# The ones of the first attention's softmax sum, issued right behind the values

## The chip, the cores and the metric

The kernel runs on one core of a Trainium2 chip. The metric is the device time of one execution in microseconds (us). Before the change it is 2966.24 us, the median of three runs (2964.18 to 2969.77).

## The reference

The program is two layers of attention and mixture of experts over x of shape (8, 512, 256), all in float32. Only the first attention matters here:

```
x = x + attention_a(layernorm(x));  x = x + experts(layernorm(x))
x = x + attention_b(layernorm(x));  x = x + experts(layernorm(x))

attention_a(h):            # 8 heads, batch 8, 512 positions
    c_q, c_kv = h @ W_DQ + b_DQ, h @ W_DKV + b_DKV          # latents of 32
    q = [c_q @ W_UQ + b_UQ, c_q @ W_QR + b_QR]              # 128 + 32 a head
    k = [c_kv @ W_UK + b_UK, h @ W_KR + b_KR]
    attn = softmax(q k' / sqrt(160));  o = attn @ (c_kv @ W_UV + b_UV)
    return o @ W_O + b_O
```

## The kernel before

The kernel is a sequence of stages, each a block in which every engine has its own program, with a barrier behind it: setup, latents, first attention (`heads_a`), a mixing stage, experts, and the same again for the second layer, then a collection. The change is in `heads_a`, in the program of TensorE.

`heads_a` goes over 64 heads (8 batches by 8 heads). Each engine's program is a software pipeline: in slot u, `item(d)` is the head that entered d slots ago, and each part of a slot works on a head of another age. `pipeline` writes 16 slots out, then a loop of three turns of 16 slots, then 16 slots more. So a slot works on several heads at once, and an engine issues its parts strictly in the order in which `slot` lists them.

The keys and queries of a head are kept in a folded form of about 100 rows, the values as the latent of 32 columns. For one head TensorE makes: the key stack (`key_stack`, L601, two instructions in the trace); four blocks of scores with the queries as rows (`scores`, L610, t = 0 to 3), from which VectorE takes the row maxima (`maximum`, L748); and one small matmul that turns the negated maxima, split into two parts by VectorE (`maximum_parts`, L752 and L754), into rows (`maximum_rows`, L617). ScalarE puts these rows below the queries (`maximum_placed`, L678), so that the next product comes out with the maximum already subtracted. In each slot TensorE also makes four transposed, shifted blocks of scores (`shifted`, L626, h = 0 to 3: one block of 128 keys for each of four heads). ScalarE exponentiates each (`exponential`, L686) into `pt`.

One slot later two groups of matmuls read these exponentials (`weighted`, L634). Both take four heads at once, each head in a column tile of 32 columns of the array (`tile_position=(0, h * DC)`), so that the four write to the four quarters of one PSUM bank. The first group multiplies by the 32 columns of values and accumulates in `p_o`; the second multiplies by 32 columns of ones and accumulates the softmax sums in `p_sum`. In the trace each group is eight MATMULs, since a float32 product is shown as two. Four slots accumulate; then ScalarE copies `p_o` and `p_sum` out (`copied`, L692 and L694). VectorE takes the reciprocals of the sums in four parts, one in each of four later slots (`reciprocals`, L731), and multiplies (`normalised`, L737).

The order of VectorE within a slot is: maxima 0 and 1, key parts (L743), maximum 2, reciprocal, maximum 3, the two instructions of the split, and in one slot of four the normalisation. That of ScalarE is: exponential 0, key copy (L673), the four placings, exponentials 1 and 2, in one slot of four the two copies, exponential 3.

The order is held by semaphores. Those which the change touches are: `scores(x, t)` waits until the maximum of t - 2 has been taken, as there are two banks of scores; `shifted(.., h)` waits for the exponential of h - 2 for the same reason; both groups wait for all four exponentials of the slot before; `maximum_rows` waits for the last instruction of the split, which belongs to the maxima of the slot before. The exponential of h = 0 waits for both groups of an earlier slot to have read `pt`, and SP's load of the next values (`vt`, once in eight slots) waits for the ones.

In the text below, "shifted 0" to "shifted 3" are the blocks h = 0 to 3 of a slot, "scores 0" and so on the blocks t, the third scores are t = 2 and the fourth t = 3, "values" and "ones" are the two groups.

Of the kernel before, what the change touches and what calls it, by code (L numbers as in the profile page):

```python
# [32 lines left out]
HA, DKA, DC, DR = 8, 128, 32, 32  # L33
# [25 lines left out]
def wait(eng, sem, value):  # L59

    if isinstance(value, int) and value <= 0:
        return
    eng.wait_ge(sem, value)
# [18 lines left out]
def pipeline(eng, items, ring, depth, slot):  # L82


    peel = -(-depth // ring)

    def turn_of_ring(turn, u, whole):
        def item(d):
            n = turn * ring + (u - d)
            if not whole and not 0 <= n < items:  # L90
                return None
            return Item(n, (u - d) % ring, turn + (u - d) // ring)

        slot(u, item)

    for turn in range(peel):
        for u in range(ring):
            turn_of_ring(turn, u, False)
    with eng.Fori(peel, items // ring) as turn:  # L99
        for u in range(ring):  # L100
            turn_of_ring(turn, u, True)
    for turn in range(items // ring, items // ring + peel):
        for u in range(ring):
            turn_of_ring(turn, u, False)
# [406 lines left out]
def heads_a(nc, C, T, L):  # L511
# [5 lines left out]
    with ExitStack() as stack:  # L517
# [16 lines left out]
        p_o, p_sum, p_k, p_m = (sp.ps(x, [P, S]) for x in ("p_o", "p_sum", "p_k", "p_m"))  # L534
# [13 lines left out]
        @block.gpsimd  # L548
        def _(eng):
            eng.memset(zeros[:], 0.0).then_inc(zeros_ready, 1)  # L550
            eng.wait_ge(zeros_ready, 1)
            eng.dma_start(T["ye"][SLOTS:SLOTS + 1, :], zeros[0:1, 0, :]).then_inc(zeros_stored, 16)
            with eng.Fori(0, E) as e:
                wait_apart(eng, C, exp_done, e * (NA // E) * QT)
                eng.dma_start(T["xe"].rearrange("(e i p) d -> e p i d", i=CT, p=P)[e], zeros[:]).then_inc(zeros_stored, 16)  # L555
            eng.wait_ge(zeros_stored, 16 * (E + 1))

        def four(x):

            return x.turn * (R // FOUR) + x.p // FOUR  # L560

        def stepped(item, u, first):

            step = (u - first) % FOUR
            return item(first + step), step
# [28 lines left out]
        @block.tensor  # L594
        def _(eng):
            def key_stack(x):
                c = x.p // HA
                if x.p % HA == 0:
                    eng.wait_ge(kk_loaded[c], (x.turn + 1) * 16)
                wait(eng, kst_ready, x.n)  # L600
                eng.matmul(p_k[:], C.gt[:, x.p % HA, :], kk[c][:], start=True, stop=True).then_inc(k_psum, 1)  # L601

            def scores(x, t):
                c = x.p // HA
                if t == 0:
                    eng.wait_ge(kst_ready, x.n + 1)
                    if x.p % HA == 0:
                        eng.wait_ge(cmb_loaded[c], (x.turn + 1) * 16)
                wait(eng, max_done, x.n * QT + (t - 1))
                eng.matmul(p_s[t % 2][:], cmb[c][:, t * P:(t + 1) * P], kst[x.p % RB][0:KS, :],  # L610
                           start=True, stop=True).then_inc(s_psum, 1)

            def maximum_rows(x):

                eng.wait_ge(mrow_ready, x.n + 1)
                wait(eng, m_ready, x.n * QT)
                eng.matmul(p_m[:, 0:P], mrow[x.p % RK][:].rearrange("p t r -> p (t r)"), C.identr[:],  # L617
                           start=True, stop=True).then_inc(m_psum, 1)

            def shifted(x, t, h):  # L620
                i = x.p % RB + h
                if t == 0:
                    eng.wait_ge(m_ready, (x.n + h + 1) * QT)
                    eng.wait_ge(cm_loaded[i], (x.turn * 2 + (x.p // RB + 1)) * 16)
                wait(eng, exp_done, four(x) * 16 + (t * FOUR + h - 1))
                eng.matmul(p_t[h % 2][:], kst[i][0:KST, t * P:(t + 1) * P], cm[i][:], start=True, stop=True).then_inc(t_psum, 1)  # L626

            def weighted(x, t, out, columns, copied, done):
                if t == 0:
                    eng.wait_ge(vt_loaded[x.p // HA], (x.turn + 1) * 16)  # L630
                    wait(eng, copied, four(x))
                eng.wait_ge(exp_done, four(x) * 16 + (t + 1) * FOUR)
                for h in range(FOUR):
                    ins = eng.matmul(out[h * DC:(h + 1) * DC, :], vt[x.p // HA][:, t, columns], pt[t % 2][:, h, :],  # L634
                                     start=(t == 0), stop=(t == QT - 1), tile_position=(0, h * DC))
                ins.then_inc(done, 1)

            def slot(u, item):
                to_shift, t = stepped(item, u, SHIFT)
                to_weigh, w = stepped(item, u, WEIGH)  # L640
                if x := item(0):
                    key_stack(x)
                if to_shift:
                    shifted(to_shift, t, 0)
                if x := item(1):
                    scores(x, 0)
                if x := item(2):
                    maximum_rows(x)
                if to_shift:
                    shifted(to_shift, t, 1)  # L650
                if x := item(1):
                    scores(x, 1)
                if to_weigh:
                    weighted(to_weigh, w, p_o, slice(0, DC), o_copied, values_done)
                if to_shift:
                    shifted(to_shift, t, 2)
                if x := item(1):
                    scores(x, 2)
                if to_weigh:
                    weighted(to_weigh, w, p_sum, slice(DC, 2 * DC), sums_ready, ones_done)  # L660
                if to_shift:
                    shifted(to_shift, t, 3)
                if x := item(1):
                    scores(x, 3)

            pipeline(eng, NA, R, NORM + FOUR - 1, slot)

        @block.scalar
# [1162 lines left out]
```

## Time and profile before

| what | value |
|---|---|
| median of three runs | 2966.24 us (2964.18 to 2969.77) |
| the profiled execution's own time | 2957.4 us |
| its span | 2955.6 us |
| TensorE (PE) busy in the span | 2391.2 us, 81% |
| VectorE (DVE) busy | 1681.2 us, 57% |
| ScalarE (ACT) busy | 1245.4 us, 42% |
| GpSimd (POOL) busy | 1277.8 us, 43% |

The shares are averages over stages with different limits, so a stage is read by its own windows. The first attention runs from about 120 to 493 us of the span. Matmul ends are modelled in the profile and overlap the next start; distances between starts are the safer measure. In a timeline, an entry in brackets is the idle time of the engine before the row, and what ended it; rows of the same kind that follow each other are merged, with their count.

### The profile page before, as it was taken

How to read it: one execution, taken by the hardware profiler on the slowest of the kernel's cores; microseconds unless marked ns; L12 is line 12 of the kernel's file. 1: busy time of each engine (PE TensorE's matmuls, PEld its weight loads, DVE VectorE, ACT ScalarE, POOL GpSimd, SP SyncE). 2: the span in 40 equal slices, each digit the busy share in tenths (PEclk: the TensorE clock that was granted, in tenths of full speed). 3: DMA queues.
4: the chain of work that ended last, by engine and by line, in shares of the span. 5: the costliest groups of instructions: out<-in, count | busy, mean ns of one | idle time of the engine just before them, and what ended most of it. 6: DMA issues, size and time to landing. Idle time of an engine off the chain costs nothing. (4 is left out here: it accounts for less than half of the span.)

```text
span 2955.6 us, 50034 instructions
## 1 busy us (share of the span) xinstructions
PE 2391.2 (81%) x15468; PEld 1790.7 (61%) x15468; DVE 1681.2 (57%) x3724; ACT 1245.4 (42%) x3020; POOL 1277.8 (43%) x1450
## 2 busy tenths in 40 slices
PE   4799997776699994399999999998898589999300
PEld 2333333454699994266666666665676489999300
DVE  4678885886344442466666666654467534444233
ACT  1377774121355552156555555665111145545100
POOL 0000000456455553445454544432154645555576
PEclk8799998897799997699999999999999789999655
DMA  3123331122455552111111111101333255555243
GB/s 92 41 94 113 110 103 68 77 89 82 155 191 171 177 187 100 44 37 48 37 52 37 41 44 36 34 23 56 113 128 114 81 171 188 173 174 171 90 121 108
DMA packets 177783, 293.36 MB, mean 99 GB/s; under 512 B 18588, under 2 KB 119903, under 8 KB 177624
## 3 DMA queue, kind: packets, MB, share of 16 engines
q1 hardware_dynamic: 136120, 161.54, 16.8%
q0 software_dynamic: 41504, 129.86, 12.9%
q8 instruction: 80, 1.31, 0.2%
q14 instruction: 79, 0.65, 0.1%
HBM read 153.60 MB, written 117.44 MB: 92 GB/s over the span
## 5 line engine op out<-in xcount | busy, mean ns | idle before, releaser
L1480 POOL TENSOR_SCALAR hb_pr<-hb_pr,hb_rec 128x128 f32<-128x128 f32 (+3 forms) x512 | 263.7, 535 | 378.1 <-DVE hb_rec L1707 377.2
L1636 ACT ACTIVATE hb_pr<-hb_p_s,hb_nmax 128x128 f32<-128x128 f32 (+3 forms) x512 | 265.5, 526 | 243.1 <-DVE hb_nmax L1703 243.1
L1703 DVE TENSOR_REDUCE hb_nmax<-hb_p_s 128x2 f32<-128x256 f32 (+3 forms) x256 | 203.2, 818 | 7.8 <-PE hb_p_s L1555 2.7
L1568 PE MATMUL hb_p_t<-k_ident,hb_pr 128*128 128x128 f32 x1280 | 180.4, 280 | 27.6 <-POOL hb_pr L1480 15.4
L748 DVE TENSOR_REDUCE ha_nmax<-ha_p_s 128x1 f32<-128x512 f32 x256 | 174.9, 690 | 46.5 <-PE ha_p_s L610 40.2
L1568 PEld LDWEIGHTS hb_p_t<-k_ident,hb_pr 128*128 128x128 f32 x1280 | 142.8, 142 | 68.8 <-issue 30.9
L686 ACT ACTIVATE ha_pt<-ha_p_t 128x512 f32<-128x512 f32 x256 | 146.5, 598 | 84.5 <-PE ha_p_t L626 82.5
L555 POOL DMA_DIRECT2D expert_in<-ha_zeros x32 | 28.1, 877 | 332.5 <-ACT ha_pt L686 321.8
L936 POOL DMA_INDIRECT expert_in<-mb_h,mb_index x128 | 126.6, 989 | 81.2 <-DVE mb_index L861 42.7
L936 POOL DMA_INDIRECT expert_in<-ma_h,ma_index x128 | 126.1, 985 | 79.4 <-DVE ma_index L861 40.8
L1489 POOL DMA_INDIRECT hb_rows<-expert_out,hb_index x128 | 131.6, 1028 | 63.9 <-issue 44.9
L1580 PE MATMUL hb_p_o<-hb_pt,hb_v 128*64 128x512 f32 (+3 forms) x1024 | 152.8, 440 | 0.8 <-ACT hb_pt L1654 0.8
L1328 POOL DMA_INDIRECT c_rows<-expert_out,c_index x128 | 130.5, 1020 | 46.7 <-issue 40.7
L626 PE MATMUL ha_p_t<-ha_cm,ha_kst 100*128 100x512 f32 x256 | 143.4, 562 | 3.5 <-ACT ha_pt L686 3.4
L1252 DVE TENSOR_TENSOR eb_hid<-eb_act,eb_p 128x320 f32<-128x320 f32 x128 | 62.2, 486 | 130.4 <-ACT eb_act L1202 130.3
L1252 DVE TENSOR_TENSOR ea_hid<-ea_act,ea_p 128x320 f32<-128x320 f32 x128 | 62.2, 486 | 129.9 <-ACT ea_act L1202 129.8
L1287 POOL TENSOR_TENSOR ea_w_lo<-ea_w,ea_w_hi 128x512 fp32r<-128x512 f32 (+1 forms) x64 | 123.1, 1924 | 11.7 <-POOL ea_w_hi L1285 11.7
L1287 POOL TENSOR_TENSOR eb_w_lo<-eb_w,eb_w_hi 128x512 fp32r<-128x512 f32 (+1 forms) x64 | 122.7, 1917 | 11.7 <-POOL eb_w_hi L1285 11.7
L626 PEld LDWEIGHTS ha_p_t<-ha_cm,ha_kst 100*128 100x128 f32 x256 | 48.6, 191 | 127.5 <-issue 62.1
L1351 DVE SCALAR_TENSOR_TENSOR k_x<-c_rows,c_weight,k_x 128x256 f32 (+1 forms) x128 | 53.5, 480 | 125.2 <-DMA c_rows<-expert_out,c_index 121.6
L1008 PE MATMUL mb_p_y<-mb_wo_t,mb_oT 128*128 128x256 f32 x512 | 120.8, 397 | 2.8 <-DMA mb_oT<-heads_b_out 2.8
L1133 PE MATMUL ea_p<-ea_xt_hi,ea_w_hi 128*128 128x320 f32 x512 | 120.2, 316 | 2.4 <-DVE ea_xt_lo L1263 2.4
(382 smaller groups left out, 6810.5 us busy)
## 6 DMA issues: line engine op xcount, KB each, us to landing
ea_w<-in_L_ffn_w SPq DMA_DIRECT2D x96, 256.0 KB
eb_w<-in_L_ffn_w SPq DMA_DIRECT2D x96, 256.0 KB
expert_in<-ha_zeros POOLq DMA_DIRECT2D x32, 640.0 KB
ea_xin<-expert_in SPq DMA_DIRECT2D x32, 640.0 KB
expert_out<-ea_y POOLq DMA_DIRECT2D x32, 640.0 KB, 4.1
eb_xin<-expert_in SPq DMA_DIRECT2D x32, 640.0 KB
expert_out<-eb_y POOLq DMA_DIRECT2D x32, 640.0 KB, 4.1
heads_b_out<-hb_o SPq DMA_DIRECT2D x64, 256.0 KB, 2.0
```

The source lines that it names most:

```text
L626: eng.matmul(p_t[h % 2][:], kst[i][0:KST, t * P:(t + 1) * P], cm[i][:], start=True, stop=True).then_inc(t_psum, 1)
L686: eng.activation(pt[t % 2][:, h, :], p_t[h % 2][:], ACT.Exp, scale=SCALE_A).then_inc(exp_done, 1)
L748: eng.tensor_reduce(nmax[x.p % RK][:, t:t + 1], p_s[t % 2][:], AX, ALU.max, negate=True).then_inc(max_done, 1)
L936: eng.indirect_dma_start(T["xe"], bass.IndirectOffsetOnAxis(ap=M.index[x.p][:, k * QT + t:k * QT + t + 1], axis=0), h2[x.p][:, t, :], None ...
L1287: eng.tensor_tensor(parts[1][:], whole[:], parts[0][:].bitcast(F32), ALU.subtract).then_inc(done, 1)
L1328: eng.indirect_dma_start(rows[x.p][:, c, :], None, T["ye"], bass.IndirectOffsetOnAxis(ap=index[x.p][:, c:c + 1], axis=0), bounds_check=SLO ...
L1480: ins = eng.tensor_scalar(pr[x.p % 2][:, h, part], pr[x.p % 2][:, h, part], rec[:, t, h:h + 1], 1.0, ALU.mult, ALU.mult)
L1489: eng.indirect_dma_start(rows[:, c, :], None, T["ye"], bass.IndirectOffsetOnAxis(ap=index[:, c:c + 1], axis=0), bounds_check=SLOTS, oob_is ...
L1568: ins = eng.transpose(p_t[:, h, at * P:(at + 1) * P], pr[x.p % 2][:, h, OFF[t] + s * P:OFF[t] + (s + 1) * P], C.ident[:])
L1580: ins = eng.matmul(p_o[h * DB:(h + 1) * DB, s * P:S], v[x.p // 4 % 2][:, s, at:at + DB], pt[x.p % 2][:, h, s, s * P:S], start=(s == 0), st ...
L1636: ins = eng.activation(pr[x.p % 2][:, h, part], p_s[t % 2][:, h, 0:(t + 1) * P], ACT.Exp, bias=nmax[:, t, h:h + 1], accum_out=sums[:, t, h ...
L1703: eng.tensor_reduce(nmax[:, t, :], p_s[t % 2][:, :, 0:(t + 1) * P], AX, ALU.max, negate=True).then_inc(max_done, 1)
```

## The change

In a slot of TensorE's program the call for the ones moves up, over shifted 2 and scores 2, and stands right behind the call for the values. Nothing else is changed; the matmuls, their operands and their semaphores are the same.

```diff
                 if to_weigh:
                     weighted(to_weigh, w, p_o, slice(0, DC), o_copied, values_done)
+                    weighted(to_weigh, w, p_sum, slice(DC, 2 * DC), sums_ready, ones_done)
                 if to_shift:
                     shifted(to_shift, t, 2)
                 if x := item(1):
                     scores(x, 2)
-                if to_weigh:
-                    weighted(to_weigh, w, p_sum, slice(DC, 2 * DC), sums_ready, ones_done)
                 if to_shift:
                     shifted(to_shift, t, 3)
```

The order of a slot is, before: key stack, shifted 0, scores 0, L617, shifted 1, scores 1, values, shifted 2, scores 2, ones, shifted 3, scores 3. After: key stack, shifted 0, scores 0, L617, shifted 1, scores 1, values, ones, shifted 2, scores 2, shifted 3, scores 3.

## Rows read from the trace of the kernel before

**Rows 1.** Windows by stage: stretch and its us, busy us (count) of each engine, clock, DMA
```profile
100.00:490.00 390.00, 371.15 (x1764) 144.63 (x1764) 311.33 (x559) 268.26 (x619) 30.99 (x35) 0.95 0.30 96
```

**Rows 2.** Windows, the 55 full slots and the drain behind them
```profile
173.95:470.11 296.16, 293.31 (x1482) 113.54 (x1480) 259.44 (x452) 222.52 (x521) 23.62 (x27) 1.00 0.33 104
470.11:487.00 16.89, 14.54 (x84) 4.09 (x88) 5.80 (x8) 10.55 (x21) 1.75 (x2) 1.00 0.23 79
```

**Rows 3.** Instructions of L754 and L731: ns min/median/max, first and last start us
```profile
L754 DVE TENSOR_TENSOR ha_mrow<-ha_nmax,ha_mrow x64: 166/168/170, 130.0 to 470.1; 128x4 fp32r<-128x4 f32 x64
...
L731 DVE RECIPROCAL ha_sums<-ha_sums x64: 893/943/953, 177.3 to 491.8; 128x128 f32<-128x128 f32 x64
```

**Rows 4.** Timeline of PE, one slot: start us, us, engine, line, instruction
```profile
336.46 1.06 PE L634 MATMUL ha_p_o<-ha_pt,ha_vt 128*32 128x512 f32 x8
337.46 0.50 PE L626 MATMUL ha_p_t<-ha_cm,ha_kst 100*128 100x512 f32 x1
337.80 0.40 PE L610 MATMUL ha_p_s<-ha_kst,ha_cmb 98*128 98x512 f32 x1
338.13 1.07 PE L634 MATMUL ha_p_sum<-ha_pt,ha_vt 128*32 128x512 f32 x8
339.13 0.50 PE L626 MATMUL ha_p_t<-ha_cm,ha_kst 100*128 100x512 f32 x1
339.47 0.40 PE L610 MATMUL ha_p_s<-ha_kst,ha_cmb 98*128 98x512 f32 x1
339.70 1.02 PE L601 MATMUL ha_p_k<-ha_kk,a_gt 65*128 65x512 f32 x2
...
340.79 0.40 PE L610 MATMUL ha_p_s<-ha_kst,ha_cmb 98*128 98x512 f32 x1
341.06 0.33 PE L617 MATMUL ha_p_m<-k_identr,ha_mrow 128*128 128x128 f32 x1
341.22 0.45 PE L626 MATMUL ha_p_t<-ha_cm,ha_kst 100*128 100x512 f32 x1
341.51 0.40 PE L610 MATMUL ha_p_s<-ha_kst,ha_cmb 98*128 98x512 f32 x1
341.84 0.64 PE L634 MATMUL ha_p_o<-ha_pt,ha_vt 128*32 128x512 f32 x4
```

**Rows 5.** Timeline of DVE, the same slot
```profile
337.18 0.74 DVE L743 SCALAR_TENSOR_TENSOR ha_kst<-ha_khi,a_lo_k,ha_p_k 128x512 fp32r<-128x512 f32 x1
338.24 0.69 DVE L748 TENSOR_REDUCE ha_nmax<-ha_p_s 128x1 f32<-128x512 f32 x1 [0.32 <-PE ha_p_s L610]
338.85 0.94 DVE L731 RECIPROCAL ha_sums<-ha_sums 128x128 f32<-128x128 f32 x1
339.90 0.69 DVE L748 TENSOR_REDUCE ha_nmax<-ha_p_s 128x1 f32<-128x512 f32 x1
340.63 0.17 DVE L752 CAST ha_mrow<-ha_nmax 128x4 fp32r<-128x4 f32 x1
340.83 0.17 DVE L754 TENSOR_TENSOR ha_mrow<-ha_nmax,ha_mrow 128x4 fp32r<-128x4 f32 x1
```

**Rows 6.** Waits in the 55 full slots: us in total, times, longest us
```profile
PEld ha_p_m L617 <- DVE ha_mrow L754: 16.4, 52, 1.2
```

**Rows 7.** Timeline of DVE, four reciprocals in the drain
```profile
474.05 3.39 DVE L731 RECIPROCAL ha_sums<-ha_sums 128x128 f32<-128x128 f32 x4 [2.11 <-ACT ha_sums L694]
```

**Rows 8.** Timeline of PE, the last slot of the stage
```profile
486.65 1.06 PE L634 MATMUL ha_p_o<-ha_pt,ha_vt 128*32 128x512 f32 x8 [0.69 <-ACT ha_pt L686]
487.53 1.04 PE L634 MATMUL ha_p_sum<-ha_pt,ha_vt 128*32 128x512 f32 x8
```

**Rows 9.** Timeline of ACT, the slot of rows 4: the idle times
```profile
339.67 0.60 ACT L686 ACTIVATE ha_pt<-ha_p_t 128x512 f32<-128x512 f32 x1 [0.55 <-PE ha_p_t L626]
341.13 0.60 ACT L686 ACTIVATE ha_pt<-ha_p_t 128x512 f32<-128x512 f32 x1 [0.87 <-PE ha_p_t L626]
```

**Rows 10.** Timeline of PE, a slot in which the loop's code turns over
```profile
382.84 0.50 PE L626 MATMUL ha_p_t<-ha_cm,ha_kst 100*128 100x512 f32 x1 [0.56 <-ACT ha_pt L686]
```

## The prediction

> **What bounds the kernel now.** I read the busy times by stage first, to see whether the stage that changes lies on the path at all. The kernel runs its stages one after another, with a barrier behind each, so a microsecond in the first attention is a microsecond of the span, although the chain that ended last on the page shows only the final collection. In the first attention TensorE is busy 371 of 390 us [rows 1]; in the 55 slots in which all parts of the pipeline run it is busy 293.31 of 296.16 us, at a granted clock of 1.00 [rows 2]. A slot there takes 296.16 / 55 = 5.385 us. (Why 55: the code takes the maxima in slots 1 to 64 and the reciprocals in slots 10 to 73; the split of the maxima runs 64 times and the reciprocals 64 times, the first reciprocal at 177.3 us, the last split at 470.1 us [rows 3]. The stretch runs from the split of slot 9 to that of slot 64.)
>
> That reads as a TensorE bound. The timelines of one slot say that it is more: the reader should follow TensorE's starts [rows 4] beside VectorE's [rows 5]. The matmul that turns the maxima into rows (L617) starts 341.06 - 340.83 = 0.23 us after the start of VectorE's last instruction of the maxima (L754, 0.17 us long), that is some 0.06 us after its end. The waits say the same: its weight load waited for L754 in 52 of these slots, 16.4 us in all [rows 6]. So there is a loop through both engines: the fourth scores (339.47) -> their maximum (339.90) -> its split (340.63, 340.83) -> L617 (341.06) -> shifted 1 and scores 1 -> values -> shifted 2 and scores 2 -> ones -> shifted 3 -> the fourth scores of the next slot. Summed over its starts: 0.43 + 0.73 + 0.20 + 0.23 + 0.16 + 0.29 + 0.33 + 1.00 + 0.34 + 0.33 + 1.00 + 0.34 = 5.38 us, the slot. TensorE alone and this loop are balanced.
>
> There is a second loop, now just shorter, and it is the one that matters. VectorE works in program order: the third maximum, a reciprocal, the fourth maximum, the split. From the third maximum: to the reciprocal 338.85 - 338.24 = 0.61; reciprocal to fourth maximum 0.86 (below); then 0.73 + 0.20 + 0.23 + 0.16 + 0.29 + 0.33 as before to the values; values to shifted 2 1.00; to the third scores 0.34; to their maximum 338.24 - 337.80 = 0.44 [rows 4, 5]. Sum 5.19 us. Today the reciprocal is done (338.85 + 0.94 = 339.79) 0.11 us before the fourth maximum can start on its scores.
>
> The 0.86 is an estimate: the reciprocal takes 0.94, and VectorE starts the next instruction early (the third maximum takes 0.69, its successor starts after 0.61), so 0.94 - 0.08. Bounds: 0.81, as reciprocals follow each other in the drain, (3.39 - 0.95) / 3 with the last of four taken at 0.95 [rows 7], and 1.05, as the pair stands today with its wait.
>
> **The change part by part.** It removes nothing and adds nothing: in each slot the four ones matmuls (eight passes in the trace) go ahead of shifted 2 and scores 2 on TensorE. No DMA, no VectorE and no ScalarE instruction moves; the loads that the ones release on SP's queue (`vt`, once in eight slots) are released about a microsecond earlier in the slot, which nobody waits for.
>
> What TensorE saves. Today a column-tiled group that stands alone takes 1.00 us from its first matmul to the next plain one (338.13 to 339.13), and comes 0.33 after the scores before it. The very last slot of the stage already has values and ones next to each other, because nothing is left to shift there: 487.53 - 486.65 = 0.88 from group to group, and the second group lasts 1.04 instead of 1.06 to 1.07 [rows 4, 8]. So the pair costs 0.88 + 0.97 = 1.85 instead of 2.00. The second 0.33 also goes, and the third scores are followed directly by shifted 3 (0.23, as the fourth scores are by the key matmul) and that by the fourth scores (0.29, as shifted 1 by scores 1, with its weights loaded ahead). A slot of TensorE alone, in the new order from shifted 2: 0.34 + 0.23 + 0.29 + 0.23 + 1.09 + 0.27 + 0.16 + 0.29 + 0.33 + 0.88 + 0.97 = 5.08 us. The first loop becomes 0.43 + 0.73 + 0.20 + 0.23 + 0.16 + 0.29 + 0.33 + 0.88 + 0.97 + 0.34 + 0.23 + 0.29 = 5.08 as well. That is 0.3 us less in a slot.
>
> By the Trainium skill, page TensorEngine Tiling (Array Packing), section Key Properties, a change of tiling mode drains TensorE, so putting the two tiled groups together should save two of the four changes in a slot. The trace agrees that a change costs something (1.00 against 0.88), and by that rule alone the result would be the 5.08 us slot, which is the second rival below.
>
> What it delays. The third scores now start behind both groups: values to third scores is 0.88 + 0.97 + 0.34 = 2.19 instead of 1.34. The second loop has this stretch in it and nothing in it gets shorter: 0.44 + 0.61 + 0.86 + 0.73 + 0.20 + 0.23 + 0.16 + 0.29 + 0.33 + 2.19 = 6.04 us. VectorE is done with the first two maxima and the key parts early (337.18 + 0.74 = 337.92 [rows 5]) and then idles until the third scores come, some 1.1 us later than that; the reciprocal, which needs only older sums, stands behind that maximum in program order and cannot fill the gap. The fourth scores are then ready early, but their maximum waits behind the reciprocal. TensorE in turn reaches L617 5.08 us after the last one and stands there for 6.04 - 5.08 = 0.96 us; queued behind it are shifted 1, scores 1 and both groups. The longest loop sets the slot: 6.04 us.
>
> Does something else become later still? ScalarE's third exponential must wait for a later shifted 2, but ScalarE now idles 0.55 and 0.87 us in a slot [rows 9], and shifted 3, the next shifted 0 and shifted 1 need exponentials that end over half a microsecond ahead of them in the new order. In the slots in which the loop's code turns over (two in this stretch), shifted 3 now waits 0.56 us for ScalarE [rows 10]; in the new order the third scores and their maximum stand ahead of shifted 3, so that wait lies beside the long loop, and I count nothing for it; if it is not covered it costs about 2 us in all.
>
> The sum. 55 x 6.04 = 332.2 us against 296.16: +36.0. Slots 6 to 9 have the groups but no reciprocal: their second loop is 6.04 - 0.61 - 0.86 + 0.61 = 5.18, against about 5.36 now, 4 x -0.2 = -0.8. The four slots of the drain have no maxima and save a little, about 0.1 each, -0.4. Together +35 us. On the profiled execution, span 2955.6 and its own time 2957.4, that gives 2992; that execution lies 9 us under the median of the runs, 2966.24, to which the same +35 is added: 3001 us.
>
> Bounds of the sum: pair at its cheapest (two groups of two passes with 0.43 from pass to pass, estimated from the 0.88: 0.86 + 0.95) and the reciprocal at 0.81 give a loop of 5.95 and +31 - 1 = +30; no saving at all from being adjacent (1.00 + 1.00) and the reciprocal at 1.05 give 6.38 and +55 - 1 = +54. I take 6.04 since its terms are rows of this same pair of instructions, or next to them.
>
> **The rivals.**
> Faster. TensorE is the bound, as its 293.31 of 296.16 busy says, and the saved drains count: 55 x (5.08 - 5.385) = -17 us, so about 2949. This needs the third maximum not to hold up the split: it decides at a second loop under 5.38 us, that is, if the way from the third scores to the start of L754 were 0.66 us shorter than its rows show (0.44 + 0.61 + 0.86 + 0.73 + 0.20 = 2.84). Without the reciprocal between the maxima it would come out at 5.17 and the change would gain. Against it: program order puts the reciprocal there in every slot, and no wait of VectorE would let the fourth maximum past it.
> No change. The gain and the longer loop cancel, or the groups together are so much cheaper that the loop stays at 5.38: values to shifted 2 would have to take 1.2 instead of 1.85, less than four passes at 0.43. Time 2966.
> Much slower. TensorE's granted clock falls from its upper level (2.4 GHz) to the lower (1.2 GHz) because TensorE now stands 0.96 us in each slot. All of TensorE's 5.08 us doubled in half of the slots would add 27 x (10.16 - 6.04) = +110, so about 3110. Against it: in the drain TensorE is busy 14.54 of 16.89 us, about the share that the new slot would have (5.08 of 6.04), at 1.00 [rows 2].
>
> **How the numbers follow.** The forecast, a loop of 5.95 to 6.38, has 0.86; faster 0.06; no change 0.04; much slower 0.04. A difference of about 0.2% (6 us) is what a measurement of this kernel can tell from none, so the chances of faster, same and slower are 0.06, 0.04 and 0.90. The forecast's own bounds give 2996 to 3020. Medians of this kernel differ by some microseconds from set to set (2964 to 2970 in the runs shown, 2957 in the profiled one), so I take 2990 to 3018, which leaves out the faster and the unchanged case, the much slower one and the far end of the bounds.
>
> **What would show it.** The forecast holds if, in the changed kernel's slots, starts of the split L754 stand about 6.0 us apart; the fourth maximum starts about 0.86 us after the reciprocal, with its scores long there; VectorE idles about 1.1 us before each third maximum, put down to the scores; TensorE's idle time before L617, put down to L754, rises to near 50 us; values to ones is 0.88; the granted clock stays at 1.00; and all stages behind take what they took. It is wrong if the distance of the splits is 5.1, if the time is lost before another matmul than L617, or if the stage's length does not change.

## The result

The changed kernel takes 3006.39 us (median of 4 runs, 3001.35 to 3009.3) against 2965.21 us before (4 runs, 2960.83 to 2969.77). The ratio is 1.0137 with a 95% interval of 1.0116 to 1.0158: it is 41 us slower, and the measurement tells that from no change. The forecast was 3001, in a range of 2990 to 3018. It had the direction and the place right; it had put the change at +35 us, and 41 came.

The profiled execution after has a span of 3005.9 us, 50.3 more than the one before. First the windows by stage (the stretch and its length; busy us and count of PE, PEld, DVE, ACT, POOL; granted clock; DMA share; GB/s). The first attention now runs from 122.5 to 537.4 us; before it ran from 120.5 to 493.5, 373.0 us.

```profile
0.00:122.50 122.50, 63.26 (x252) 35.20 (x252) 61.36 (x195) 28.83 (x40) 13.05 (x26) 0.88 0.20 58
122.50:537.40 414.90, 355.54 (x1728) 152.24 (x1728) 295.88 (x528) 260.14 (x608) 27.40 (x32) 0.94 0.28 90
537.40:2107.40 1570.00, 1349.13 (x9584) 1051.94 (x9584) 908.33 (x1988) 723.37 (x1932) 756.86 (x969) 0.93 0.24 80
2107.40:2433.60 326.20, 248.15 (x1117) 191.76 (x1118) 183.17 (x585) 43.05 (x60) 143.21 (x142) 0.85 0.34 118
2433.60:3005.90 572.30, 375.78 (x2789) 374.03 (x2787) 225.47 (x428) 188.64 (x380) 336.28 (x283) 0.83 0.46 147
```

The stage that was changed is 41.9 us longer, almost exactly the difference of the medians. The other stages ran the same code: before, the other four stretches took 120.5, 1565.5, 324.3 and 572.3 us. In this execution the first three of them are 2.0, 4.5 and 1.9 us longer. These 8.4 us are spread between executions: the one profiled before was itself 9 us under the median of its kernel, and the medians, 41 us apart, leave no room for them.

Within the stage, the full slots and the slots at its end have to be read apart:

```profile
175.35:500.98 325.63, 278.79 (x1457) 121.76 (x1456) 249.08 (x446) 219.31 (x514) 23.61 (x27) 1.00 0.30 95
500.98:508.70 7.72, 5.93 (x24) 1.88 (x24) 3.96 (x8) 3.35 (x8) 0.88 (x1) 0.76 0.00 0
508.70:537.40 28.70, 20.98 (x96) 5.87 (x96) 9.88 (x13) 11.45 (x23) 0.88 (x1) 0.74 0.14 46
```

The first row is slots 10 to 63 (54 of the 55 of [rows 2]): 6.03 us each, with TensorE busy 278.79 of 325.63 us where it had next to no free time before, and the granted clock still at its upper level (1.00, 2.4 GHz). The second row is slot 64, the last with maxima and the first without a key stack, 7.72 us instead of 5.34; the third is the drain, 28.7 us instead of 23.3. In these two the granted clock is 0.76 and 0.74: for part of them it was at its lower level (1.2 GHz). From the starts of the last instruction of the maxima's split in the two traces:

| part of the stage, us | before | after | difference |
|---|---|---|---|
| filling, from the first key matmul to slot 9 | 53.4 | 52.8 | -0.6 |
| slots 10 to 63 | 290.8 | 325.6 | +34.8 |
| slot 64 | 5.3 | 7.7 | +2.4 |
| drain | 23.3 | 28.7 | +5.3 |
| sum | 372.9 | 414.8 | +41.9 |

Now the slot itself. Timeline of TensorE in the changed kernel; lines behind the change have one number less than before (L753 was L754). It answers to [rows 4].

```profile
345.31 1.06 PE L634 MATMUL ha_p_o<-ha_pt,ha_vt 128*32 128x512 f32 x8
346.19 1.04 PE L634 MATMUL ha_p_sum<-ha_pt,ha_vt 128*32 128x512 f32 x8
347.17 0.50 PE L626 MATMUL ha_p_t<-ha_cm,ha_kst 100*128 100x512 f32 x1
347.50 0.39 PE L610 MATMUL ha_p_s<-ha_kst,ha_cmb 98*128 98x512 f32 x1
347.73 0.39 PE L626 MATMUL ha_p_t<-ha_cm,ha_kst 100*128 100x512 f32 x1
347.96 0.39 PE L610 MATMUL ha_p_s<-ha_kst,ha_cmb 98*128 98x512 f32 x1
348.19 1.02 PE L601 MATMUL ha_p_k<-ha_kk,a_gt 65*128 65x512 f32 x2
...
349.28 0.39 PE L610 MATMUL ha_p_s<-ha_kst,ha_cmb 98*128 98x512 f32 x1
350.63 0.33 PE L617 MATMUL ha_p_m<-k_identr,ha_mrow 128*128 128x128 f32 x1 [0.96 <-DVE ha_mrow L753]
```

And VectorE in the same slot, which answers to [rows 5]:

```profile
346.36 0.74 DVE L742 SCALAR_TENSOR_TENSOR ha_kst<-ha_khi,a_lo_k,ha_p_k 128x512 fp32r<-128x512 f32 x1
347.93 0.69 DVE L747 TENSOR_REDUCE ha_nmax<-ha_p_s 128x1 f32<-128x512 f32 x1 [0.83 <-PE ha_p_s L610]
348.54 0.94 DVE L730 RECIPROCAL ha_sums<-ha_sums 128x128 f32<-128x128 f32 x1
349.40 0.63 DVE L747 TENSOR_REDUCE ha_nmax<-ha_p_s 128x1 f32<-128x512 f32 x1
350.06 0.32 DVE L751 CAST ha_mrow<-ha_nmax 128x4 fp32r<-128x4 f32 x1
350.41 0.17 DVE L753 TENSOR_TENSOR ha_mrow<-ha_nmax,ha_mrow 128x4 fp32r<-128x4 f32 x1
```

Read the two together. The third scores start at 347.50, 2.19 us behind the values, and VectorE has stood 0.83 us for them (1.08 us on average over slots 10 to 63). The fourth scores start at 347.96 and are long there, but their maximum starts at 349.40, 0.86 us after the reciprocal started: it no longer waits for scores but for the engine. L617 starts 0.22 us behind the last of the split, and TensorE has stood 0.96 us for it, with nothing to do in its own order. The longest waits of VectorE and TensorE in slots 10 to 63 (in total, times, longest) say the same. The last two are one stop, seen at the weight load (PEld) and at the matmul (PE), and the second answers to [rows 6]:

```profile
DVE ha_nmax L747 <- PE ha_p_s L610: 70.4, 93, 1.2
PEld ha_p_m L617 <- DVE ha_mrow L753: 64.9, 51, 1.4
PE ha_p_m L617 <- DVE ha_mrow L753: 45.7, 53, 1.0
```

### The profile page after: what moved, and what is told of

The parts are those of the page before. It is cut to its first block and busy times, and to the rows that moved or that the text cites. A ratio compares the mean times of both kernels' runs of the same rounds, so it can differ in the third digit from the quotient of the medians.

```text
span 3005.9 us, 50034 instructions
## 1 busy us (share of the span) xinstructions
PE 2391.9 (80%) x15468; PEld 1805.2 (60%) x15468; DVE 1674.2 (56%) x3724; ACT 1244.0 (41%) x3020; POOL 1276.8 (42%) x1450
## 5 line engine op out<-in xcount | busy, mean ns | idle before, releaser
L1132 PE MATMUL eb_p<-eb_xt_hi,eb_w_hi 128*128 128x320 f32 x512 | 120.2, 316 | 2.4 <-DVE eb_xt_lo L1262 2.4
```

Source lines behind the costliest of these rows:

```text
L1132: ins = eng.matmul(out, left(a, k), right(b, k), start=(n == 0), stop=(n == len(steps) - 1))
```

## The experiments

The theory that is tested: the slot is set by the loop third scores, their maximum, reciprocal, fourth maximum, split, L617, shifted 1, scores 1, both groups, third scores. The rivals: two column-tiled groups next to each other are slow in themselves; VectorE's sum of work sets the slot; TensorE's clock or ScalarE does. The clock is answered by the windows above: it was 1.00 in the slots that became longer. "Slot" below is the mean of slots 10 to 63 from the trace of each run (5.39 us before, 6.03 after; the 6.06 in the expectations is the mean with slot 64), and the ratio is against the kernel before on the same chip.

**Taking the reciprocal out of the loop, in two places.** Behind the split:

```diff
                     maximum(x, 2)
-                if to_norm:
-                    reciprocals(to_norm, part)
-                if x := item(1):
                     maximum(x, 3)
                     maximum_parts(x)
+                if to_norm:
+                    reciprocals(to_norm, part)
```

> The changed kernel, with the reciprocal moved on VectorE behind the split of the maxima (third maximum, fourth maximum, split, reciprocal). Theory (the loop third scores, third maximum, reciprocal, fourth maximum, split, L617, both groups sets the slot): the 0.86 us of the reciprocal leave the loop, which becomes about 0.44 + 0.60 + 0.66 + 0.20 + 0.22 + 0.16 + 0.29 + 0.33 + 0.88 + 0.95 + 0.34 = 5.1 us, so the slot falls from 6.06 to 5.1 to 5.2, below the 5.385 of the kernel before; 55 slots x -0.2 to -0.3 is -11 to -16 us against before, about 2950 us. Rival 1 (two column-tiled groups next to each other are slow in themselves): TensorE's order is the same, so the slot stays at 6.06 and the time at about 3006. Rival 2 (TensorE's clock or ScalarE's exponentials hold the slot): also about 3006.

Measured: 2958.14 us, ratio 0.9974 (0.9961 to 0.9986), slot 5.20 us. And in front of the third maximum, where VectorE now waits:

```diff
+                if to_norm:
+                    reciprocals(to_norm, part)
                 if x := item(1):
                     maximum(x, 2)
-                if to_norm:
-                    reciprocals(to_norm, part)
-                if x := item(1):
                     maximum(x, 3)
```

> The changed kernel, with the reciprocal moved on VectorE ahead of the third maximum, into the gap in which VectorE waits for the third scores. Theory: the gap is about 1.1 us and the reciprocal 0.86, so it vanishes from the loop: slot 5.1 to 5.2 us, time about 2950, as with the reciprocal behind the split; in the one slot of four with a normalisation it may fit less well, then up to 0.2 us more there. If instead VectorE's sum of work sets the slot, neither place of the reciprocal matters and the slot stays at 6.06, 3006 us.

Measured: 2954.20 us, 0.9965 (0.9950 to 0.9979), slot 5.20 us. Its VectorE:

```profile
316.58 0.74 DVE L742 SCALAR_TENSOR_TENSOR ha_kst<-ha_khi,a_lo_k,ha_p_k 128x512 fp32r<-128x512 f32 x1
317.24 0.95 DVE L730 RECIPROCAL ha_sums<-ha_sums 128x128 f32<-128x128 f32 x1
318.50 1.29 DVE L747 TENSOR_REDUCE ha_nmax<-ha_p_s 128x1 f32<-128x512 f32 x2 [0.31 <-PE ha_p_s L610]
319.82 0.17 DVE L751 CAST ha_mrow<-ha_nmax 128x4 fp32r<-128x4 f32 x1
```

The reciprocal lies in the gap, there is still 0.31 us of it left, and the third and fourth maxima are merged into one row because nothing stands between them. The same VectorE work in another order, with the same TensorE order, is 48 to 52 us faster than the changed kernel. That rules out the adjacent groups, VectorE's sum of work and ScalarE, whose order is also unchanged, as causes of the longer slot. The time lies 4 to 8 us above the expected 2950, since the drain was not shorter but 2 us longer than before (25.2 and 25.6 us; more on this below) and the slot came at the upper end.

**The same move without the change.**

> The kernel before, with the reciprocal alone moved behind the split. Theory: before the change the loop through the fourth scores (5.38 us) sets the slot and the reciprocal is done 0.1 us before the fourth maximum may start, so nothing changes: slot 5.36 to 5.39, 2965 us within 0.3%. If the reciprocal already cost something before the change (VectorE's order as the bound), this kernel would be faster by up to 0.2 us a slot, 2955.

Measured: 2968.77 us, 1.0010 (1.0001 to 1.0020), slot 5.47 us. The reciprocal costs nothing where it stood before the change, as expected. Three slots of four kept 5.34 to 5.37 us, but the fourth, with the normalisation, became 5.67: the reciprocal and the normalisation in a row delay the first two maxima. So the place before the change was slightly the better one for the order before the change.

**Less of the same term.**

```diff
-                columns = slice(part * P, (part + 1) * P)
+                columns = slice(part * P, part * P + P // 2)
```

> The changed kernel, with each reciprocal over 64 columns instead of 128 (half of the reciprocals are left out). Theory: the reciprocal stands in the loop that sets the slot with its whole way to the next instruction, 0.86 us; at half the columns that is some 0.40 to 0.50 us, so the slot falls by that amount, from 6.06 to 5.6 to 5.7, 55 times: about 20 to 25 us, 2982 to 2986. If the slot was set by TensorE (drains, clock) or ScalarE, it stays at 6.06.

This kernel leaves out half of the reciprocals, so its output is not that of the program. Measured (one run): 2973.87 us, slot 5.57.

```profile
335.13 0.69 DVE L747 TENSOR_REDUCE ha_nmax<-ha_p_s 128x1 f32<-128x512 f32 x1 [0.84 <-PE ha_p_s L610]
335.73 0.54 DVE L730 RECIPROCAL ha_sums<-ha_sums 128x64 f32<-128x64 f32 x1
336.19 0.63 DVE L747 TENSOR_REDUCE ha_nmax<-ha_p_s 128x1 f32<-128x512 f32 x1
```

From the reciprocal to the fourth maximum it is now 336.19 - 335.73 = 0.46 instead of 0.86 us, 0.40 less. The slot is 0.46 less: 0.40 by this term, in full, and the rest because the first instruction of the split takes 0.17 us in every slot here, where it takes 0.32 in every second slot of the changed kernel. The time lies 8 us under the expected 2982 to 2986, since the slots at the end gained too: the stage is 32 us shorter, 25 by slots 10 to 63 and 7 by slot 64 (5.57 us) and the drain (23.7 us).

**The groups next to each other, but below.** The values move down to the ones instead:

```diff
-                if to_weigh:
-                    weighted(to_weigh, w, p_o, slice(0, DC), o_copied, values_done)
                 if to_shift:
                     shifted(to_shift, t, 2)
                 if x := item(1):
                     scores(x, 2)
                 if to_weigh:
+                    weighted(to_weigh, w, p_o, slice(0, DC), o_copied, values_done)
                     weighted(to_weigh, w, p_sum, slice(DC, 2 * DC), sums_ready, ones_done)
```

> The groups next to each other as in the changed kernel, but at the lower of the two places: the values move down to the ones, behind shifted 2 and scores 2 (order: scores 1, shifted 2, scores 2, values, ones, shifted 3, scores 3). Theory: the saving of 0.3 us of TensorE is the same, and the third scores now come early, so the loop with the reciprocal shrinks to about 4.1 us; the loop through the fourth scores becomes 0.43 + 0.73 + 0.20 + 0.22 + 0.16 + 0.29 + 0.23 + 0.34 + 0.33 + 0.88 + 0.95 + 0.34 = 5.1 us. Slot 5.1 to 5.2, about 2950 us. Rival 1 (adjacent groups are slow in themselves): as slow as the changed kernel, about 3006.

Measured: 2960.26 us, 0.9983 (0.9973 to 0.9993), slot 5.34. The direction is as expected, the size a third of it. Most slots did take 5.13 to 5.18 us; every fourth took some 5.56, the one with the normalisation:

```profile
256.97 0.69 DVE L736 TENSOR_TENSOR a_ut<-ha_o,ha_sums 128x512 f32 x1
257.58 1.28 DVE L747 TENSOR_REDUCE ha_nmax<-ha_p_s 128x1 f32<-128x512 f32 x2
...
257.66 0.41 PE L626 MATMUL ha_p_t<-ha_cm,ha_kst 100*128 100x512 f32 x1
258.32 0.49 PE L610 MATMUL ha_p_s<-ha_kst,ha_cmb 98*128 98x512 f32 x1 [0.25 <-DVE ha_nmax L747]
```

The first maximum starts at 257.58 behind it and ends near 258.27; the third scores use the same bank and started only at 258.32, 0.66 us after shifted 2 instead of 0.34, with both groups queued behind. I had not counted this wait, since in the other orders a group of matmuls lies between the second and the third scores. One more slot, at a turn of the loop's code, took 8.12 us: TensorE stood 1.14 us for ScalarE there, and the granted clock then fell to its lower level for 3.4 us. So the saving of being adjacent is real (5.15 instead of 5.36 in three slots of four), and what the change lost it lost by where it put the pair.

**L617 behind scores 1.** This takes the split and L617 out of the way of scores 1. In the kernel with the early reciprocal:

```diff
-                if x := item(2):
-                    maximum_rows(x)
                 if to_shift:
                     shifted(to_shift, t, 1)
                 if x := item(1):
                     scores(x, 1)
+                if x := item(2):
+                    maximum_rows(x)
```

> The kernel with the reciprocal ahead of the third maximum, and on TensorE the small matmul that makes rows of the maxima (L617) moved behind scores 1. Theory: the loop third scores, maxima, split, L617, shifted 1, scores 1, groups (5.15 us) loses the split and L617, since scores 1 wait only for the fourth maximum; TensorE's own work is left as the bound, 5.0 to 5.1 us: 3 to 7 us less, about 2949 us. Rival: the placings and the exponential behind them on ScalarE come about 0.4 us later and hold shifted 3: slot unchanged or longer, 2954 us or more.

Measured: 2940.43 us, 0.9922 (0.9909 to 0.9936), slot 5.07. This is faster than both kernels by a clear margin: 25 us under the one before. TensorE has no stop in most slots; one of them, from scores 0 on:

```profile
338.18 0.40 PE L610 MATMUL ha_p_s<-ha_kst,ha_cmb 98*128 98x512 f32 x1
338.42 0.40 PE L626 MATMUL ha_p_t<-ha_cm,ha_kst 100*128 100x512 f32 x1
338.65 0.40 PE L610 MATMUL ha_p_s<-ha_kst,ha_cmb 98*128 98x512 f32 x1
338.89 0.22 PE L617 MATMUL ha_p_m<-k_identr,ha_mrow 128*128 128x128 f32 x1
339.04 0.64 PE L634 MATMUL ha_p_o<-ha_pt,ha_vt 128*32 128x512 f32 x4
```

It gained more than expected, 14 us against the early reciprocal alone instead of 3 to 7: most slots take 4.85 to 4.93 us, less than the 5.0 that I took for TensorE's own order. From scores 0 to the values it is 339.04 - 338.18 = 0.86 us here and was 341.84 - 340.79 = 1.05 in [rows 4]. The rival came true only at the two turns of the loop's code: TensorE stood 0.99 and 1.14 us for ScalarE there, in slots of 6.29 and 6.41 us, and behind the second the granted clock fell for 3.4 us, in a slot of 6.56 us. The same move in the kernel before:

> The kernel before, groups apart, with L617 moved behind scores 1 alone. Theory: before the change the slot was set by two things of nearly the same length, TensorE's own order and the loop through the split and L617; with the split out of the loop only TensorE's order is left, and L617 costs it less there (no stop between scores 0 and shifted 1, and 0.24 + 0.15 instead of 0.33 ahead of the groups): about 5.2 us, 55 x -0.18 = -10 us, 2955 us. If TensorE had been the only bound, the gain would be that of the smaller cost of L617 alone, the same 0.15 us; if neither, none.

Measured: 2952.77 us, 0.9961 (0.9947 to 0.9975), slot 5.22, as expected. By its own expectation this run cannot tell the loop from TensorE's order alone: both give the same gain. And in the changed kernel, with the reciprocal where it was:

> The changed kernel (groups next to each other, reciprocal where it was), with L617 moved behind scores 1 alone. Theory: the loop with the reciprocal loses the split and L617, but keeps the reciprocal and both groups: third scores to maximum 0.44, reciprocal 0.61, fourth maximum 0.86, its end and scores 1 0.72, L617 0.24, values 0.15, ones 0.88, shifted 2 0.95, third scores 0.34: 5.2 us instead of 6.06; 55 x -0.85 is -47 us against the changed kernel, about 2958 us. Rival: if the third scores' lateness acts through ScalarE or the clock instead of this loop, the slot stays near 6.

Measured: 2972.20 us, 1.0030 (1.0017 to 1.0043), slot 5.53: 34 us better than the changed kernel, but 0.3 us a slot short of what I expected. The timelines show the slip:

```profile
339.68 0.17 DVE L753 TENSOR_TENSOR ha_mrow<-ha_nmax,ha_mrow 128x4 fp32r<-128x4 f32 x1
...
339.91 0.33 PE L617 MATMUL ha_p_m<-k_identr,ha_mrow 128*128 128x128 f32 x1
340.17 0.64 PE L634 MATMUL ha_p_o<-ha_pt,ha_vt 128*32 128x512 f32 x4
```

L617 still starts 0.23 us behind the split, and it is still ahead of the groups. I had taken the loop over scores 1, but the one over the split and L617 is still there and is longer; with the reciprocal in it, it sets the slot, and summed again over these starts it gives 0.44 + 0.61 + 0.86 + 0.66 + 0.20 + 0.23 + 0.26 + 0.88 + 0.95 + 0.34 = 5.43, the shorter of its two kinds of slot (5.44 and 5.58).

**The end of the stage.** For the 7 us of the slots at the end, two experiments. A filler, whose result is not used, in place of the key stack that is no longer made there:

```diff
                 if x := item(0):
                     key_stack(x)
+                elif to_shift:
+                    cols = S if item(2) else S // 2
+                    eng.wait_ge(kst_ready, NA)
+                    eng.matmul(p_k[:, 0:cols], C.gt[:, 0, :], kk[1][:, 0:cols], start=True, stop=True)
```

> The changed kernel, with one more key matmul (its result is not used) at the start of each of the last slots, in which no key stack is left to make: all 512 columns in slots 64 and 65, 256 in slots 66 to 68. Theory: 35 of the lost 41 us are the longer slot, and the 7 us that the forecast lacks are TensorE's granted clock, which fell to 0.5 at 501.6 and 508.5 us, in slots 64 and 65, where TensorE stands longer than in the full slots because the key stack is gone. With the filler the granted clock stays at 1.00 until the stage ends, slot 64 falls from 7.7 to about 6.0 us, the drain behind the last split from 28.7 to 23 to 24 us, and the full slots stay at 6.06: time about 3000 us, 6 to 7 under the changed kernel. Rival: the clock falls there for another reason; then the drain stays at 28 us or more and the time at 3006 to 3008.

Measured: 3002.61 us (3000.98 to 3008.67), 1.0136 (1.0120 to 1.0152). In the trace slot 64 fell to 6.09 us, as expected, and the drain to 25.6 instead of the expected 23 to 24: the clock held through slot 64 and then fell for 3.4 us. The times do not show a gain (ratio 1.0136 against 1.0137). In the kernel with the early reciprocal it did nothing:

> The kernel with the reciprocal ahead of the third maximum, with the same filler in the last slots. Theory: its full slots stay at 5.19; the drain behind the last split, 25.2 us with the clock at 0.5 from 466.8 to 470.2, falls to about 23.5: some 2 us less, 2952 us. Rival: the filler itself lengthens the drain's slots by 0.2 to 0.4 us each and eats the gain: no difference.

Measured: 2953.86 us, 0.9972 (0.9961 to 0.9982), drain 25.6 us, the clock low for 3.4 us as without it. So the filler is no cure. The second experiment undoes the change in these slots alone:

```diff
                 if to_weigh:
                     weighted(to_weigh, w, p_o, slice(0, DC), o_copied, values_done)
-                    weighted(to_weigh, w, p_sum, slice(DC, 2 * DC), sums_ready, ones_done)
+                    if item(0):
+                        weighted(to_weigh, w, p_sum, slice(DC, 2 * DC), sums_ready, ones_done)
                 if to_shift:
                     shifted(to_shift, t, 2)
                 if x := item(1):
                     scores(x, 2)
+                if to_weigh and not item(0):
+                    weighted(to_weigh, w, p_sum, slice(DC, 2 * DC), sums_ready, ones_done)
```

> The changed kernel, with the groups apart as before the change in the last slots alone (64 to 69, those without a key stack). Theory: the 55 full slots lose 35 us as in the changed kernel; the rest of its loss sits in the last slots, where the key stack no longer fills TensorE's stop and the granted clock fell. With the order before the change there, slot 64 takes 5.2 to 5.4 us instead of 7.7, the drain behind the last split 23.4 instead of 28.7, the clock stays at 1.00 until the stage ends: the stage is some 7 us shorter, the time about 2999 us. Rival: the low clock comes from the pace of the full slots ahead of it (TensorE's stop of 1 us in each) and not from the order in the last slots: then the clock falls there too, and the drain stays at 26 us or more.

Measured: 2999.10 us (2998.42 to 3000.01), 1.0121 (1.0103 to 1.0140). Its windows for slot 64 and the drain:

```profile
499.41:504.78 5.37, 4.40 (x24) 1.51 (x24) 3.97 (x8) 3.35 (x8) 0.00 (x0) 1.00 0.00 0
504.78:528.10 23.32, 16.11 (x96) 4.36 (x96) 9.86 (x13) 11.75 (x23) 1.75 (x2) 0.97 0.17 57
```

Slot 64 is back at 5.4 us, the drain at 23.3, and the clock falls only 1.4 us before the end of the stage. The full slots ahead were as slow as in the changed kernel (6.04 us), so their pace alone is not what lowers the clock. In the traces the loss is divided: 35 us in the full slots, 7 us in the last ones. The times fit this: 2999.10 against 3006.39 us, and the slowest run of the one is faster than the fastest of the other. But the intervals of the two ratios overlap (1.0103 to 1.0140 and 1.0116 to 1.0158), and how much of the 7 us the order itself makes is taken up again below.

## Why the prediction was right, and where it was short

- That the stage's 55 full slots are on the path, and that a loop through both engines and not TensorE alone sets the slot: right. TensorE has 47 us free in slots 10 to 63 now, and the time went up.
- That the saving is real: right. Group to group 0.88 us, the pair 1.86, third scores to shifted 3 0.23, shifted 3 to the fourth scores 0.23 (0.29 was taken). Where the reciprocal is out of the loop, in the two kernels with it moved, the slot is 0.19 us under the one before. By the Trainium skill, page TensorEngine Tiling (Array Packing), section Key Properties, a change of tiling mode drains TensorE. The trace agrees that a change costs time: from its first matmul a group takes 0.88 us to a tiled group behind it and 0.98 to 1.00 us to a plain matmul. The rival built on that rule (the first in the list of the prediction, "Faster", which it calls the second) did not come: the loop set the time.
- That the loop with the reciprocal becomes the longest, at 6.04: it measured 6.03. The term that no row of before showed, reciprocal to fourth maximum, was put at 0.86 and measured 0.86. That the sum met the slot to 0.01 us is in part luck, as two of its terms were off and cancel on average: the fourth maximum to its split was taken at 0.73 and took 0.66, and the two instructions of the split stand 0.35 instead of 0.20 us apart in every second slot, as the first of them takes 0.32 there and 0.17 in the others. So the slot alternates between 5.96 and 6.10; why the split does so is open.
- Slots 6 to 9: put at -0.8, measured -0.6 with the filling.
- The step that failed is the end of the stage. I put the drain at -0.4, and of the clock I wrote that it stays at 1.00, with the busy share of the drain before as the reason. The drain measured +5.3, and slot 64 +2.4 instead of the +0.66 of its longer loop. The granted clock was at its lower level for 3.4 us from 501.6 us and for 13.7 us from 508.5 us. I had only thought of the full slots, in which the clock did stay. In slot 64 there is no key stack, so the stop ahead of L617, with the same loop, is longer:

```profile
499.48 0.47 PE L610 MATMUL ha_p_s<-ha_kst,ha_cmb 98*128 98x512 f32 x1
501.20 0.33 PE L617 MATMUL ha_p_m<-k_identr,ha_mrow 128*128 128x128 f32 x1 [1.25 <-DVE ha_mrow L753]
...
501.65 0.62 PE L610 MATMUL ha_p_s<-ha_kst,ha_cmb 98*128 98x512 f32 x1
502.20 1.94 PE L634 MATMUL ha_p_o<-ha_pt,ha_vt 128*32 128x512 f32 x8
503.91 1.60 PE L634 MATMUL ha_p_sum<-ha_pt,ha_vt 128*32 128x512 f32 x8
...
508.92 0.47 PE L617 MATMUL ha_p_m<-k_identr,ha_mrow 128*128 128x128 f32 x1 [1.72 <-DVE ha_mrow L753]
```

  From values to ones it is 1.71 us at the low clock, where it is 0.88 at the high one. The much slower rival named a fall of the clock, but for half of all slots; it came for some 17 us at the end.

  What lowers the clock is not settled, and the stop of 1.25 us alone does not. The kernel with the groups apart in the last slots has the same stop at the same place, and the clock stayed at 1.00:

```profile
499.64 0.33 PE L617 MATMUL ha_p_m<-k_identr,ha_mrow 128*128 128x128 f32 x1 [1.25 <-DVE ha_mrow L756]
...
500.09 0.40 PE L610 MATMUL ha_p_s<-ha_kst,ha_cmb 98*128 98x512 f32 x1
500.42 1.06 PE L634 MATMUL ha_p_o<-ha_pt,ha_vt 128*32 128x512 f32 x8
```

  Up to the values of slot 64 the two kernels issue the same instructions, and in the changed kernel the clock had fallen before these. So the order in the last slots is not shown to bring the first fall. It goes with the one in the drain: over all traces, one of each kernel, the clock fell to its lower level for 3.4 us or more in the drain in seven of the nine kernels whose groups are adjacent there, also in both with the reciprocal moved alone, whose longest stop ahead of L617 at the end is 0.77 us. It fell only 0.9 to 2.3 us before the end of the stage in the four with the groups apart. The two exceptions, adjacent and without such a fall, are the kernel with the values moved down and the one with the early reciprocal and L617 moved.
- Together: 36 - 0.8 - 0.4 was expected, and 34.8 + 2.4 + 5.3 - 0.6 = 41.9 came, with 41 in the medians. The 55 full slots were close (37.2 against 36.0; the excess lies in slot 64); the drain was not.

## What to carry to other kernels

A busy share near 100% does not say that an engine is the only bound. Where an instruction starts in every slot right behind the end of one on another engine (here 0.06 us), sum the distances between starts around every loop that comes back to the same instruction a slot later, and see which one the move lengthens. Moving work forward on the busy engine delays all that stood behind it, and what counts is the slowest consumer of that, with whatever stands beside it in program order on its own engine (here a reciprocal that cost nothing for as long as its result came 0.1 us before the next scores). If the move is worth having, move the other engine's work too: reciprocal into the new gap and L617 behind scores 1 turned +1.4% into -0.8%. And check the slots at the ends of a pipeline by themselves, where parts of the work are missing.

## What the runs showed of the hardware

- The granted clock stayed at 1.00 through 54 slots in which TensorE stood 0.87 us of 6.03 on average. In the same kernel it fell 0.44 us after the end of a stop of 1.25 us, and again inside a stop of 1.72 us; in another kernel a stop of 1.25 us, with the same instructions around it, passed at 1.00. At the lower level a pair of groups takes 1.71 us from group to group against 0.88.
- A VectorE instruction that is ready starts before its predecessor ends: 0.86 us behind a reciprocal of 0.94, 0.46 behind one of 0.54, the same 0.08 early in both, and the early one is shown shorter (0.63 instead of 0.69).
